# Outputs of two units loaded in eight pieces, and fewer small VectorE operations, in a two-layer mixture-of-experts kernel

### What is the reference?

```python
def _L1_conv_ref(x, w1, b1, w2, b2):              # KERNELS = (1, 3, ..., 13), n_k = 7
    gap = jnp.mean(x, axis=(2, 3))
    hmid = jax.nn.relu(jnp.einsum('bc,ec->be', gap, w1) + b1)
    s = jax.nn.relu(jnp.einsum('be,ce->bc', hmid, w2) + b2)
    q_s = jnp.clip(jnp.floor(s), 0, n_k - 2).astype(jnp.int32)
    q_b = q_s + 1
    pools = jnp.stack([_maxpool_same(x, k) for k in KERNELS], axis=2)
    ...  # s_out, b_out: the pools q_s and q_b of each channel
    return (s - q_s) * b_out + (q_b - s) * s_out + x

x = x + _L0_conv_ref(_ln_c(x), ...)
t = t + _L0_ffn_ref(_ln_t(t), ...)                # top 2 of softmax(router), gelu(x W1 + b1) W2 + b2
x = x + _L1_conv_ref(_ln_c(x), ...)
t = t + _L1_ffn_ref(_ln_t(t), ...)
```

### What does the change do?

The outputs of units 0 and 1 are loaded in eight pieces each instead of four. The weights of the pools come from three operations instead of nine, with constants that GpSimd makes at the start. The moments of the statistics leave out one multiplication by 0.5 and one addition of epsilon, which move into other operations; normalising multiplies and adds instead of subtracting and multiplying, so its shift is made in the mixers too. The counts are read in PSUM instead of being copied first. The row lists take five operations instead of eight. The table of steps stays, but for the pieces' numbers.

```diff
+PIECES = [GROUPS, GROUPS, QUARTERS, GROUPS]
-    steps = [(read, "outputs", b, 0, 1, 2, 3)]
+    steps = [(read, "outputs", b, *range(GROUPS))]
...
         def piece(u, q):
-            return slice(q * BLOCKS // pieces(u), (q + 1) * BLOCKS // pieces(u))
+            return slice(q * BLOCKS // PIECES[u], (q + 1) * BLOCKS // PIECES[u])
...
-            pool.iota(step_no[:], [[1, KERNELS]], base=0, channel_multiplier=0, **big).then_inc(s_const, 1)
+            pool.iota(rise[:, 1:KERNELS], [[-1, KERNELS - 1]], base=0, channel_multiplier=0, **big).then_inc(s_const, 1)
+            pool.memset(rise[:, 0:1], 2.0).then_inc(s_const, 1)
...  # likewise fall and least: eight operations in all
-            def rsqrt(v, y, tmp):
-            def moments(st, n, m, v, tmp, eps):
+            def moments(st, n, m2, v, tmp, eps, rstd):
                 op(dve.tensor_tensor(tmp, st[:, :, 1], st[:, :, 4], ALU.subtract))
-                op(dve.tensor_tensor(m, st[:, :, 1], st[:, :, 4], ALU.add))
-                op(dve.tensor_scalar(m, m, 0.5, None, ALU.mult))
+                op(dve.tensor_tensor(m2, st[:, :, 1], st[:, :, 4], ALU.add))
                 op(dve.scalar_tensor_tensor(tmp, tmp, 0.25, tmp, ALU.mult, ALU.mult))
-                op(dve.tensor_tensor(v, st[:, :, 2], st[:, :, 5], ALU.add))
+                op(dve.scalar_tensor_tensor(v, st[:, :, 2], 2 * n * eps, st[:, :, 5], ALU.add, ALU.add))
                 op(dve.scalar_tensor_tensor(v, v, 1.0 / (2 * n), tmp, ALU.mult, ALU.add))
-                op(dve.tensor_scalar(v, v, eps, None, ALU.add))
...  # the inverse root as before
+            def token_stats(eps):
+                moments(stats[:], P // 2, mean2[:], var[:], tmp_s[:], eps, rstd[:])
+                op(dve.scalar_tensor_tensor(shift[:], mean2[:], -0.5, rstd[:], ALU.mult, ALU.mult))
...
-                        ins = dve.tensor_scalar(dst[:, t, :], src[:, t, :], mean[:, t:t + 1], rstd[:, t:t + 1],
-                                                ALU.subtract, ALU.mult)
+                        ins = dve.tensor_scalar(dst[:, t, :], src[:, t, :], rstd[:, t:t + 1], shift[:, t:t + 1],
+                                                ALU.mult, ALU.add)
...
-                bank = read()
-                op(dve.tensor_copy(prefix[:].rearrange("p e t -> p (e t)"), bank[:, 0:EXPERTS * BLOCKS]))
-                dve.sem_inc(s_freed[(turned.n - 1) % 2], 1)
-                bank = read()
-                op(dve.tensor_copy(total[:].rearrange("p e t -> p (e t)"), bank[:, 0:EXPERTS * BLOCKS]))
-                dve.sem_inc(s_freed[(turned.n - 1) % 2], 1)
+                prefix, total = [read()[:, 0:EXPERTS * BLOCKS] for _ in range(2)]
...  # both banks are freed after the two operations that add prefix and take off total
-                op(dve.tensor_copy(rows_f[:, 0:2, :], acc_ps[:, 0:2 * n].rearrange("p (a q) -> p a q", a=2)))
+                hi, lo = acc_ps[:, 0:n], acc_ps[:, n:2 * n]
+                op(dve.tensor_copy(rows_f[:, 0, :], hi))
+                op(dve.tensor_tensor(rows_f[:, 0, :], rows_f[:, 0, :], lo, ALU.add))
                 dve.sem_inc(s_acc_free, 1)
-                op(dve.tensor_tensor(rows_f[:, 0, :], rows_f[:, 0, :], rows_f[:, 1, :], ALU.add))
                 op(dve.tensor_scalar(rows_f[:, 1, :], rows_f[:, 0, :], 0.0, float(EMPTY), ALU.is_equal, ALU.mult))
-                op(dve.scalar_tensor_tensor(rows_f[:, 0, :], rows_f[:, 0, :], -1.0, rows_f[:, 1, :], ALU.add, ALU.add))
-                op(dve.tensor_copy(tile_rows[hot][:, :, 1, :], rows_f[:, 0, :].rearrange("p (j h) -> p j h", h=HALVES)))
-                op(dve.tensor_scalar(rows_f[:, 1, :], rows_f[:, 0, :], float(TOKENS), -float(TOKENS), ALU.is_ge, ALU.mult))
-                op(dve.tensor_tensor(rows_f[:, 1, :], rows_f[:, 1, :], rows_f[:, 0, :], ALU.add))
-                op(dve.tensor_scalar(tile_rows[hot][:, :, 0, :], rows_f[:, 1, :].rearrange("p (j h) -> p j h", h=HALVES),
-                                     float(TOKENS - 1), None, ALU.min))
+                to = tile_rows[hot][:].rearrange("p a j h -> p a (j h)")
+                op(dve.scalar_tensor_tensor(to[:, 1, :], rows_f[:, 0, :], -1.0, rows_f[:, 1, :], ALU.add, ALU.add))
+                op(dve.tensor_scalar(to[:, 0, :], to[:, 1, :], TOKENS - 1, None, ALU.bitwise_and))
...
-                ...  # nine operations on mix_hot and mix_s, the weights of the pools
+                op(dve.tensor_scalar(mix_hot[:, 0, :], rise[:], mix_s[:, 0:1], 0.0, ALU.add, ALU.max))
+                op(dve.scalar_tensor_tensor(mix_hot[:, 1, :], fall[:], mix_s[:, 0:1], least[:], ALU.subtract, ALU.max))
+                op(dve.tensor_tensor(mix_hot[:, 0, :], mix_hot[:, 0, :], mix_hot[:, 1, :], ALU.min))
                 op(add_weighted(0))
```

More of the change, by code:

```diff
@@ L45 @@
 EMPTY = 2 * PAIRS
+BIG = 3.0e38
 RING = 5
@@ L236, in build @@
         row_lo = sb("row_lo", [P, BLOCKS], BF16)
-        step_no = sb("step_no", [P, KERNELS])
+        rise = sb("rise", [P, KERNELS])
+        fall = sb("fall", [P, KERNELS])
+        least = sb("least", [P, KERNELS])
         par = sb("par", [P, LATER])
@@ L251, in build @@
         stats = sb("stats", [P, BLOCKS, 6])
-        mean = sb("mean", [P, BLOCKS])
+        mean2 = sb("mean2", [P, BLOCKS])
         rstd = sb("rstd", [P, BLOCKS])
@@ L273, in build @@
         share = [sb(f"share{b}", [P, CHOICES, BLOCKS]) for b in range(IMAGES)]
-        prefix = sb("prefix", [P, EXPERTS, BLOCKS])
         upto = sb("upto", [P, EXPERTS, BLOCKS])
-        total = sb("total", [P, EXPERTS, BLOCKS])
         seats = sb("seats", [P, 3, 2 * EXPERTS])
@@ L296, in build @@
         tile_expert = [sb(f"tile_expert{i}", [P, LOADS], I32) for i in range(2)]
-        tile_rows = [sb(f"tile_rows{i}", [P, TILES, 2, HALVES], U32) for i in range(2)]
+        tile_rows = [sb(f"tile_rows{i}", [P, 2, TILES, HALVES], U32) for i in range(2)]
         gap_parts = sb("gap_parts", [P, GROUPS])
@@ L300, in build @@
         mix_h = sb("mix_h", [EXPERTS, 1])
-        mix_s = sb("mix_s", [P, 4])
-        mix_hot = sb("mix_hot", [P, 3, KERNELS])
+        mix_s = sb("mix_s", [P, 1])
+        mix_hot = sb("mix_hot", [P, 2, KERNELS])
         xg = sb("xg", [P, RING, HALVES, P])
@@ L370, in build @@
         s_buf = sem("work_buffers_free")
-        s_y_in = [[sem(f"outputs{u}_piece{q}_loaded") for q in range(GROUPS if u == UNITS - 1 else QUARTERS)]
-                  for u in range(UNITS)]
+        s_y_in = [[sem(f"outputs{u}_piece{q}_loaded") for q in range(PIECES[u])] for u in range(UNITS)]
         s_shared = sem("last_outputs_times_shares")
@@ L376, in build @@
         PARAMETERS = 2
-        IDENT, CONSTS = 2, 18
+        IDENT, CONSTS = 2, 25
         BANKS = (1 + 2 * GROUPS + 3) + UNITS * (GROUPS + 2) + IMAGES * (2 * GROUPS + 2)
@@ L383, in quarter @@
             return slice(q * BLOCKS // QUARTERS, (q + 1) * BLOCKS // QUARTERS)
-        def pieces(u):
-            return GROUPS if u == UNITS - 1 else QUARTERS
         def piece(u, q):
-            return slice(q * BLOCKS // pieces(u), (q + 1) * BLOCKS // pieces(u))
+            return slice(q * BLOCKS // PIECES[u], (q + 1) * BLOCKS // PIECES[u])
         def combined(u):
@@ L446, in store_image @@
                 u = UNITS - IMAGES + b
-                for q in range(pieces(u)):
-                    sp.wait_ge(s_ln, combined(u) + (q + 1) * GROUPS // pieces(u))
+                for q in range(PIECES[u]):
+                    sp.wait_ge(s_ln, combined(u) + (q + 1) * GROUPS // PIECES[u])
                     sp.dma_start(out[b][:, piece(u, q), :], tok[b][:, piece(u, q), :]).then_inc(s_done, 16)
@@ L469, in _ @@
                 weights(u)
-            sp.wait_ge(s_done, 16 * sum(pieces(u) for u in range(UNITS - IMAGES, UNITS)))
+            sp.wait_ge(s_done, 16 * sum(PIECES[u] for u in range(UNITS - IMAGES, UNITS)))
         @block.gpsimd
@@ L501, in _ @@
             pool.iota(rank_no[:], [[-1, EXPERTS]], base=EXPERTS, channel_multiplier=0, **big).then_inc(s_const, 1)
-            pool.iota(step_no[:], [[1, KERNELS]], base=0, channel_multiplier=0, **big).then_inc(s_const, 1)
+            pool.iota(rise[:, 1:KERNELS], [[-1, KERNELS - 1]], base=0, channel_multiplier=0, **big).then_inc(s_const, 1)
+            pool.memset(rise[:, 0:1], 2.0).then_inc(s_const, 1)
+            pool.iota(fall[:, 1:KERNELS - 1], [[1, KERNELS - 2]], base=2, channel_multiplier=0, **big).then_inc(s_const, 1)
+            pool.memset(fall[:, 0:1], 2.0).then_inc(s_const, 1)
+            pool.memset(fall[:, KERNELS - 1:], BIG).then_inc(s_const, 1)
+            pool.memset(least[:, 0:1], 1.0).then_inc(s_const, 1)
+            pool.memset(least[:, 1:KERNELS - 2], 0.0).then_inc(s_const, 1)
+            pool.memset(least[:, KERNELS - 2:], -BIG).then_inc(s_const, 1)
             def gather(t, d):
@@ L511, in gather @@
                     pool.indirect_dma_start(xg[:, s, h, :], None, xn_rows[unit],
```

(63 more changed lines are left out.)

### What did one profiled run look like?

The page is one execution under the profiler, slowest core; times in us unless marked ns, Lnnn a source line. Parts: engine busy times, 40 slices in busy tenths (PEclk is TensorE's granted clock), DMA queues, the critical chain, the costliest instruction groups (busy, mean ns, idle before and its releaser), DMA issues.

```text
span 1121.3 us, 14549 instructions
## 1 busy us (share of the span) xinstructions
PE 810.7 (72%) x4233; PEld 683.7 (61%) x4233; DVE 565.6 (50%) x1308; ACT 516.3 (46%) x1407; POOL 616.5 (55%) x590
## 2 busy tenths in 40 slices
PE   1854389897867867986689488975996677796780
PEld 0434268785767655864678376854786565674670
DVE  8957902280500291999775296999681003300005
ACT  1405045562444445653266156643393443453563
POOL 1000266676655675788623755888646466665640
PEclk9876579997988888998589689998798788998895
DMA  8001344453565742553137733543256446555456
GB/s 317 1 0 57 123 149 125 139 156 98 174 193 187 248 156 87 172 158 118 38 109 236 254 110 109 183 138 102 65 162 220 135 128 201 194 157 174 133 162 225
DMA packets 54557, 165.23 MB, mean 147 GB/s; under 512 B 13632, under 2 KB 13645, under 8 KB 54224
## 3 DMA queue, kind: packets, MB, share of 16 engines
q1 hardware_dynamic: 36304, 128.87, 34.6%
q0 software_dynamic: 18176, 35.44, 10.8%
HBM read 134.89 MB, written 31.20 MB: 148 GB/s over the span
## 4 chain that ended last, share of the span: by engine, by line
PE 40%; DVE 26%; ACT 10%; another core or an unknown queue 10%; issue 8%; DMA 3%; POOL 2%; SPq 0%; POOLq 0%; ACTq 0%; DVEq 0%
PE h_ps L783 14%; PE yT_ps L796 12%; DVE state L1302 6%; DVE work L1288 4%; DVE work L1283 4%; ACT hT L596 4%; PE turn_ps L718 4%; PE acc_ps L735 3%; DVE tok L1252 2%; PE acc_ps L755 2%; DVE work L1296 2%; PE xT_ps L772 2%; ACT yT L607 1%; PE h_ps L886 1%
## 5 line engine op out<-in xcount | busy, mean ns | idle before, releaser
L511 POOL DMA_INDIRECT xg<-xn_rows,tile_rows x284 | 305.4, 1075 | 243.1 <-DVEq L1218 126.6
L520 POOL DMA_INDIRECT y_rows<-yr,tile_rows x284 | 306.9, 1080 | 236.1 <-ACT yr L616 147.5
L783 PE MATMUL h_ps<-xT,expert 128*128 128x256 f32 (+1 forms) x1376 | 317.7, 381 | 64.9 <-ACT hT L596 37.7
L796 PE MATMUL yT_ps<-hT,expert 128*128 128x256 f32 (+1 forms) x1376 | 300.2, 369 | 34.9 <-ACT yT L607 21.6
L596 ACT ACTIVATE hT<-h_ps,expert 128x256 f32<-128x256 f32 (+1 forms) x688 | 250.7, 451 | 154.7 <-PE h_ps L783 70.0
L783 PEld LDWEIGHTS h_ps<-xT,expert 128*128 128x128 f32 x1376 | 244.4, 213 | 103.1 <-issue 52.6
L796 PEld LDWEIGHTS yT_ps<-hT,expert 128*128 128x128 f32 x1376 | 247.5, 209 | 71.6 <-ACT yT L607 26.1
L1252 DVE SCALAR_TENSOR_TENSOR tok<-work,share,tok 128x128 f32<-128x128 f32 x224 | 61.2, 346 | 340.3 <-DMA work<-y_rows 336.9
L607 ACT ACTIVATE yT<-yT_ps,expert 128x256 f32<-128x256 f32 (+1 forms) x172 | 72.9, 444 | 170.3 <-PE yT_ps L796 92.4
L584 ACT ACTIVATE xT<-xT_ps 128x256 f32<-128x256 f32 x144 | 56.4, 392 | 117.8 <-PE xT_ps L772 59.7
L772 PE MATMUL xT_ps<-ident,xg 128*128 128x128 f32 x284 | 61.2, 298 | 58.2 <-DMA xg<-xn_rows,tile_rows 45.4
(11 more groups left out here) (210 smaller groups left out, 661.1 us busy)
## 6 DMA issues: line engine op xcount, KB each, us to landing
expert<-in_experts SPq DMA_DIRECT2D x172, 514.5 KB
work<-y_rows SPq DMA_DIRECT2D x24, 512.0 KB
xn_rows<-work SPq DMA_DIRECT2D x16, 512.0 KB, 4.4
xg<-xn_rows,tile_rows POOLq DMA_INDIRECT x284
y_rows<-yr,tile_rows POOLq DMA_INDIRECT x284
tok<-in_x_tokens SPq DMA_DIRECT2D x8, 512.0 KB, 6.9
state<-in_x SPq DMA_DIRECT2D x2, 2048.0 KB, 17.1
work<-y_rows SPq DMA_DIRECT2D x16, 256.0 KB, 6.1
```

The costliest lines, as they stand in the source:

```text
L511: pool.indirect_dma_start(xg[:, s, h, :], None, xn_rows[unit], bass.IndirectOffsetOnAxis(ap=tile_rows[unit % 2][:, at, 0, h:h + 1], axis=0)) \
L520: pool.indirect_dma_start(y_rows[unit], bass.IndirectOffsetOnAxis(ap=tile_rows[unit % 2][:, at, 1, h:h + 1], axis=0), yr[:, s, h, :], None ...
L783: mm = pe.matmul(h_ps[c // 2][:, c % 2, cols], expert[:, t.load(h) % W_RING, c * P:(c + 1) * P], xT[:, t.slot(2), cols], start=True, stop= ...
L796: mm = pe.matmul(yT_ps[:, cols], expert[:, t.load(h, d) % W_RING, HIDDEN + c * P:HIDDEN + (c + 1) * P], hT[:, s, c, cols], start=(c == 0), ...
```

### What were the times without the change?

| | |
|---|---|
| time, median of 3 | 992.01 us (990.96 to 994.5) |
| span of the profiled execution | 1121.3 us |
| busy: TensorE, VectorE, ScalarE, GpSimd | 810.7, 565.6, 516.3, 616.5 us |
| chain that ended last, by engine | TensorE 40%, VectorE 26%, ScalarE 10%, unknown queue 10%, issue 8% |
| GpSimd idle before gathers, for the row list (L1218) | 126.6 us |
| mean granted TensorE clock | 0.844 |

### Did it help?

About level: a run takes 0.45% less time than it did.

The changed kernel took 987.32 us (median of 20) against 991.85 us before: ratio 0.9955, 95% interval 0.9934 to 0.9976, which is 4.5 us less (2.4 to 6.5). The forecast was 986.3 us.

What follows compares the result with a forecast made beforehand. VectorE's chain of small dependent operations was taken to bound three places, TensorE's fixed order the others. Start 2.8 plus mixers 3.4 makes 6.2 us off 992.0; less half a microsecond for issues, 986.3 us; range 981.5 to 990.8.

Steps and rivals of the forecast that it cites:

- making the pool weights with three operations: Both mixers: three operations replace nine, 1.7 us off each, 3.4 us in all, passed on because TensorE later waits longer.
- the start gives 2.8 us: Start-up, before the first gather: VectorE's savings on counts, row list and two earlier moments count in full, 2.8 us.
- The two earlier moments: Start-up: two operations fewer in each of two earlier moments, at 0.20 us each, give 0.9 us.
- The row list: Start-up: three operations like a 0.20 us cast go and the first copy halves, 0.8 us off.
- The counts: Start-up: the two copies of counts, from 104.39 to 105.53, go; 1.1 us off.
- smaller pieces let VectorE begin 1.5 us sooner: Mixers: half-size output pieces start VectorE perhaps 1.5 us sooner, lost as it idles 22.66 us after normalising; no gain.
- the sixteen issues: Output loads: sixteen issues instead of eight cost half a microsecond, taken off the gain.
- The rival: Two units: sixteen output loads delay queued expert weights some 4 us each, giving 994 us; no chance of its own given.

### Why the forecast time was nearly right, and one of its steps was not

The main cause: the change shortens VectorE's chain of small dependent operations in three places where everything waits for it, the start and the two mixers. The traces show about 1.7 us less in each mixer and about 2.3 us at the start, 5.7 us in all, and the kernel took 4.5 us less (987.32 against 991.85 us, interval of the gain 2.4 to 6.5). The output loads in eight pieces gave nothing: alone they left the time at 993.76 us, ratio 1.001 (0.9982 to 1.0038).

That these places pass their time on was tested by lengthening them. With 28 more small operations in each mixer, 11.4 us by their durations, the kernel before took 11.3 us more (7.6 to 14.9). With 28 more ahead of the first row list, 7.4 us, it took 7.2 us more (4.0 to 10.4). A place that passes on what is added, and behind which the next engine still waits in the changed kernel (TensorE 18 us in all after the mixers, GpSimd 125.5 us before its first gather), also passes on what is taken away.

- The forecast: making the pool weights with three operations gives 1.7 us a mixer, because TensorE waits longer than that for the last pool. Right in mechanism, and a little large: its own rows give 2.34 less 0.7, which is 1.6. Nine operations took 2.28 us in an undisturbed trace and three take 0.78 us, 1.5 us less. The stretch from the end of adding the outputs to the last pool falls from 123.3 to 121.6 us, with the pool weights alone as with the shorter moments besides. With the pool weights alone the kernel took 989.50 us, ratio 0.9967 (0.9935 to 0.9999).
- The forecast: the start gives 2.8 us. The places were right, the size too large. The two earlier moments bring the input of the gate's products from 71.7 to 70.8 us (means of five and three traces, which spread over 1.1 and 0.8 us), 0.9 us as forecast. The row list gives 0.8 us as forecast. The counts were mis-sized: 0.6 us instead of 1.1. One of the two copies had run while TensorE made the second product, and now VectorE waits 0.78 us for that product. TensorE's clock adds a spread of its own: the granted clock rose to 2.4 GHz at 83 to 86 us, fell back at 89 to 92 us, and the first router products ended between 95.7 and 98.7 us over the traces. In the changed kernel's trace that took back 1.7 us; but a kernel with the old start had it worst, so whether it is a cost of the change stays open.
- The forecast: smaller pieces let VectorE begin 1.5 us sooner, and this is lost while it waits 22.66 us for TensorE and ScalarE to turn the image back. This is the step that failed; that its outcome held is luck. The start is sooner as forecast (3.8 to 4.2 us after the first issue, where it was 5.2 to 5.8). The 22.66 us are only in the one profiled execution of before, in which ScalarE stood idle for a cause that the profile can't name; in every later trace VectorE waits 1.5 us there, or 2.4 once, and with the pieces in the wait is no longer than without them. The gain is lost in the loads: in the first mixer the second piece landed 1.4 to 2.6 us after VectorE had finished the first, in the second mixer 0.4 to 0.6 us. Its last load is issued 1.3 us after the first load of all and takes 6.4 to 7.5 us to land in the first mixer, while the DMA engines are busy nearly all the time (0.81 to 1.00 of each microsecond in the changed kernel's trace). SyncE's issues, 0.5 to 0.6 us apart, are early enough; that the loads hold each other up is argued, not shown. From the first issue to the end of the additions, eight pieces took 23.5 to 24.6 us in the first mixer and 22.4 to 22.7 in the second; four took 22.7 to 23.1 and 22.8 to 23.2.
- The forecast: the sixteen issues cost half a microsecond. By the means of these stretches the additions end 0.9 us later in the first mixer and 0.5 us sooner in the second, 0.4 us lost in all. No time resolves so little.
- The rival: the sixteen loads hold back the expert weights by 4 us in each of two units, and the kernel gets slower. In the first unit SyncE did issue the next weights later, 9.5 to 9.7 us after the first output load and not 4.7 to 4.8. But in no trace with eight pieces does TensorE wait for an expert's weights. With the pieces alone no slowing beyond 3.8 us in all can hide in the interval.

On the pieces, the Trainium skill (DMA: Bandwidth & Descriptors, Anatomy of one DMA) splits a transfer into about 2 us that don't depend on its size and a term of bytes over 436 GB/s. Its fit is for loads issued by GpSimd; an estimate by its second term for the first pair, 0.5 MB instead of 1 MB, is 1.2 us. The traces show 1.0 to 2.0 us for loads issued by SyncE, about that. It doesn't carry to the second piece, which is the one that decided.

On the small operations, the Trainium skill (VectorE: DVE Perf Modes, The TRN2 errata) says that each VectorE operation pays a fixed cost whatever its size, measured near 150 cycles. The trace agrees: operations on 1 to 7 elements a lane take 0.15 to 0.30 us, most of those on 256 elements 0.42 us. The 28 added ones take 0.20 us each with their gaps.

What stays open: the changed kernel with the nine old operations put back took 988.17 us, ratio 0.9934 (0.9904 to 0.9965). By the traces it should have lost 3 us against the changed kernel and did not. Either chance placed the executions so, or the operations at the start bring more than the stretches show. Against the second speaks the changed kernel with its loads in four pieces: it has the same start, and took 2.7 us less than the kernel before, 5.0 at most by its interval. No run settles it. Tile stretches that the change doesn't touch differ by as much: from the last pool of the first mixer to the next load of outputs the traces have 70 to 78 us. So how much of the 4.5 us comes from the start and how much from the mixers rests on durations in the traces, and not on times.

### What carries over to other kernels?

Where one engine's chain of small dependent operations stands between two stages, count operations, not elements, and lengthen the chain by a known amount: the addition can be made several times the gain, and shows whether the place passes time on. Cutting a load into smaller pieces helps only until the second piece is late; look up when the second piece lands, and whether its user is done with the first by then. And when the span of a profiled execution is far from the timed ones, read from it single durations, and not which wait decides.

### What was not expected of the hardware?

- One execution of the unchanged kernel had ScalarE idle for an unnamed cause in 73 waits ahead of the GELUs and two kinds of copies of the tiles, 175 us in all, and its span was 1121.3 us, where its timed executions take 987 to 1000.
- Executions of one kernel on one chip spread over 12.6 us (987.75 to 1000.33), nearly three times the effect, so parts of about 3 us were resolved by the trace alone.
- VectorE's scan read its operand from PSUM in 0.69 us, as it had from SBUF; the two operations that take PSUM directly took 0.42 us, as before.
